# First products, kept input and second batch element's input rearranged in a two-layer mixture-of-experts kernel

## The diff under test

In the start, all of the first `x` tiles go first on SyncE's queue, pair 1 of the input weights next, and pair 0 of the output weights, which ScalarE's queue carried, behind those. ScalarE makes a one-element copy (its table load comes with it) before it issues the first weights, now as one DMA. The first weights' high part is made by VectorE in place of ScalarE. `turn_x` works by half tiles, and the second tile's transposes stand between the first products. `first` goes by kinds: high by high and rest-weight by high for both blocks of a tile, then high by rest of `x`, and iteration 0 has an order of its own (`first_operands`). The first element's raw `x` is copied by ScalarE from PSUM into `mix` (four copies) and stored from there in iteration 1; before, GpSimd added high part and rest again in iteration 6 and one block was held in `x_raw`. The four VectorE transposes of the second element's `x`, which stood at the end of iteration 0, and the five rests that VectorE makes of it, three at the end of iteration 1 and two at that of iteration 2, are spread over iterations 0 to 3. The steps on `gate_vecs` move from iterations 1 to 3 to iterations 5 to 7.

```diff
     X_BATCH = [0, 1, 0, 1]
-    X_MADE = [[X_T1, X_T2, X_T3, X_T4], [X_B11, X_B21, X_B22, X_T2, X_T1, X_T3, X_T4],
+    X_MADE = [[X_T2, X_T3, X_T1, X_T4], [X_B11, X_B21, X_T2, X_T1, X_T3, X_T4, X_B22],
               [X_B11, X_B21, X_T1, X_B22, X_T2, X_T3, X_T4], [X_B11, X_T1, X_B22, X_T2, X_T3, X_B21, X_T4]]
-    LOW_DVE = [[X_T1, X_T2, X_T3, X_T4], [X_B11, X_B21, X_B22, X_T2, X_T1], [X_T3, X_T4], [X_T2, X_T3, X_B21]]
+    LOW_DVE = [[X_T2, X_T3, X_T1, X_T4], [X_B11, X_B21, X_T2, X_T1, X_B22], [X_T3, X_T4], [X_T2, X_T3, X_B21]]
     LOW_POOL = [[], [X_T3, X_T4], [X_B11, X_B21, X_T1, X_B22, X_T2],
...
                         .then_inc(x_loaded[2 * t + h], 16)
-            for j in range(1, J):
+            load_pair(1, share_wi[0], share_wo[0])
+            load_pair_down(0, share_wi[0], share_wo[0])
+            for j in range(2, J):
                 load_pair(j, share_wi[0], share_wo[0])
-                load_pair_down(j, share_wi[0], share_wo[0])
+                load_pair_down(j - 1, share_wi[0], share_wo[0])
+            load_pair_down(J - 1, share_wi[0], share_wo[0])
...
-                if b:
-                    sp.wait_ge(x_back, 4)
-                    sp.dma_start(held_x[1].rearrange("n p t -> p n t"), spill[:, :, :]).then_inc(x_out[1], 16)
-                else:
-                    sp.wait_ge(x_kept, 3)
-                    for i, src in enumerate([back[:, 0, :], back[:, 1, :], x_raw[:, :], back[:, 2, :]]):
-                        sp.dma_start(held_x[0, i], src).then_inc(x_out[0], 16)
+                sp.wait_ge(x_back if b else raw_kept, 4)
+                src = spill[:, :, :] if b else mix[:, 0:TB, :, :].rearrange("p t k n -> p (t k) n")
+                sp.dma_start(held_x[b].rearrange("n p t -> p n t"), src).then_inc(x_out[b], 16)
...
-            def x_as_whole():
-                pool.wait_ge(x_ready_pool[1], len(LOW_POOL[1]))
-                pool.wait_ge(x_ready[1], len(LOW_DVE[1]))
-                for n, op in enumerate([X_B11, X_B21, X_B22]):
-                    pool.tensor_tensor(back[:, n, :], x_hi[:, 0, op, :].bitcast(f32), x_lo[:, 0, op, :].bitcast(f32),
-                                       ALU.add).then_inc(x_kept, 1)
             def mixture(b, o):
...
             weight_sums(0, 1)
+            down_low(0, 0)
             up_low(0, 1)
-            down_low(0, 0)
-            for j in (2, 3, 0):
-                weight_sums(0, j)
             for it in range(NS):
                 if it in UP_SPLIT:
-                    if UP_SPLIT[it][0]:
+                    if it in (0, 3) or it > 4:
                         weight_sums(*UP_SPLIT[it])
                     down_low(*DN_SPLIT[it])
+                if it in (0, 1):
+                    weight_sums(*UP_SPLIT[it + 1])
                 if it in ROWS_SPLIT:
...
                         x_low(1, op)
-                if it == 6:
-                    x_as_whole()
                 if it in MIX:
...
-            def first(blk):
-                c, t = BLOCK[blk]
-                ps = [up_ps[0], up_ps[1], up_ps[2], aux_ps][USED.index(blk)]
+            def turn_x(t, h):
+                pe.wait_ge(x_loaded[2 * t + h], 16)
                 for k in range(DK):
-                    w = 2 * k + c
-                    b, op = [[(0, X_B11), (0, X_B21)], [(1, 0), (0, X_B22)]][t][k]
-                    if blk == "11" and k == 0:
+                    for j in range(2 * h, 2 * h + 2):
+                        mm = pe.transpose(out_ps[t][k][:, j * P:(j + 1) * P], nat_x[:, t, j, k * P:(k + 1) * P],
+                                          ident[:, :])
+                    if h:
+                        mm.then_inc(x_turned, 1)
+            def first(t):
+                blocks = USED[2 * t:2 * t + 2]
+                banks = [[up_ps[0], up_ps[1]], [up_ps[2], aux_ps]][t]
+                x_at = [[(0, X_B11), (0, X_B21)], [(1, 0), (0, X_B22)]][t]
+                for k in range(DK):
+                    b, op = x_at[k]
+                    pe.wait_ge(first_x_hi, 2 * t + k + 1)
+                    if (t, k) == (0, 0):
+                        pe.wait_ge(first_hi, 1)
+                    for blk, ps in zip(blocks, banks):
+                        pe.matmul(ps[:, :], wu_hi[:, J - 1, 2 * k + BLOCK[blk][0], :], x_hi[:, b, op, :],
+                                  start=k == 0, stop=False, skip_group_check=True)
+                    if (t, k) == (0, 0):
                         pe.wait_ge(first_w, 1)
-                    if blk == "11":
-                        pe.wait_ge(first_x, k + 1)
-                    if blk == "22":
-                        pe.wait_ge(first_x, 3 + k)
-                    mm = product(ps[:, :], wu_hi[:, J - 1, w, :], wu_lo[:, J - 1, w, :], x_hi[:, b, op, :],
-                                 x_lo[:, b, op, :], k == 0, k == DK - 1)
-                mm.then_inc(up_done, 1)
+                    for blk, ps in zip(blocks, banks):
+                        pe.matmul(ps[:, :], wu_lo[:, J - 1, 2 * k + BLOCK[blk][0], :], x_hi[:, b, op, :],
+                                  start=False, stop=False, skip_group_check=True)
+                    if t == 0:
+                        turn_x(1, k)
+                for k in range(DK):
+                    b, op = x_at[k]
+                    pe.wait_ge(first_x, 2 * t + k + 1)
+                    for blk, ps in zip(blocks, banks):
+                        mm = pe.matmul(ps[:, :], wu_hi[:, J - 1, 2 * k + BLOCK[blk][0], :], x_lo[:, b, op, :],
+                                       start=False, stop=k == DK - 1, skip_group_check=True)
+                        if k == DK - 1:
+                            mm.then_inc(up_done, 1)
...
                         pe.wait_ge(out_taken[t], evacuated(t, p - 1))
-                if s == 0:
-                    pe.wait_ge(t_made[0], 4 if (blk, k) == ("11", 1) else 3)
+                if s == 0 and blk in ("11", "22"):
+                    pe.wait_ge(raw_kept, {("11", 0): 1, ("11", 1): 2, ("22", 0): 3, ("22", 1): 4}[blk, k])
+                    if blk == "22":
+                        pe.wait_ge(t_made[0], 3)
                 cols = slice(k * P, (k + 1) * P)
...
                     mm.then_inc(down_done, 1)
+            def first_operands():
+                down(0, "11", 0)
+                down(0, "11", 1)
+                down(0, "21", 0)
+                down(0, "21", 1)
+                up(1, "P1")
+                up(1, "P6")
+                down(0, "22", 0)
+                up(1, "P2")
+                down(0, "22", 1)
+                up(1, "P7")
+                down(0, "12", 0)
+                up(1, "P5")
+                down(0, "12", 1)
+                up(1, "P4")
+                up(1, "P3")
...
-            def turn_x(t, k):
-                for j in range(T // P):
-                    if k == 0 and j % 2 == 0:
-                        pe.wait_ge(x_loaded[2 * t + j // 2], 16)
-                    mm = pe.transpose(out_ps[t][k][:, j * P:(j + 1) * P], nat_x[:, t, j, k * P:(k + 1) * P],
-                                      ident[:, :])
-                mm.then_inc(x_turned, 1)
             def turn_y(b, n):
...
             pe.wait_ge(zeros_made, 1)
-            warm(6)
+            warm(5)
             pe.wait_ge(ident_made, 3)
-            for k in range(DK):
-                turn_x(0, k)
-            for k in range(DK):
-                turn_x(1, k)
-            warm(2)
-            first("11")
-            first("21")
-            first("22")
-            first("12")
+            turn_x(0, 0)
+            turn_x(0, 1)
+            warm(1)
+            first(0)
+            first(1)
             for it in range(NS):
+                if it == 0:
+                    first_operands()
+                    continue
                 if it == X_STEP[3] - 1:
...
             def load_first():
-                for k in range(DK):
-                    act.dma_start(stage_up[:, 0, 2 * k:2 * k + 2, :],
-                                  share_wi[0][k * P:(k + 1) * P, 0:2 * P].rearrange("p (f c) -> p f c", c=P))\
-                        .then_inc(up_loaded[0], 16)
-                act.dma_start(stage_dn[:, 0:2, :], share_wo[0][0:2 * P, :].rearrange("(f p) d -> p f d", p=P))\
-                    .then_inc(dn_loaded[0], 16)
+                act.dma_start(stage_up[:, 0, 0:4, :].rearrange("p s c -> p (s c)").rearrange("p (k n) -> p k n", k=DK),
+                              share_wi[0][:, 0:2 * P].rearrange("(k p) n -> p k n", p=P)).then_inc(up_loaded[0], 32)
...
                         act.wait_ge(pair_step, 5 * B)
+                    if b == 0:
+                        act.wait_ge(x_out[0], 16)
                     for k in range(DK):
...
+            def keep_raw(n):
+                t, k = divmod(n, DK)
+                act.wait_ge(x_turned, 2 * t + 2)
+                act.wait_ge(first_x, n + 1)
+                if n == 3:
+                    act.wait_ge(t_made[0], 3)
+                act.copy(mix[:, t, k, :], out_ps[t][k][:, :]).then_inc(raw_kept, 1)
```

(88 more changed lines are left out.)

## The computation

```python
def _dense(x, wi, wo):                       # wi 256 x 1024, wo 1024 x 256
    return jax.nn.relu(x @ wi) @ wo
s0, s1, s2 = (_dense(x, share_wi[i], share_wo[i]) for i in range(3))
out_a, out_b = ...                           # the same with expert type_idx and type_idx + 1
expert_out = out_a * wa + out_b * wb         # wa, wb from a softmax of gate_vecs
g = softmax(relu(gi @ gate_w1) @ gate_w2)    # gi: token 0 of expert_out, s0, s1, s2
x = x + expert_out * g0 + s0 * g1 + s1 * g2 + s2 * g3
h = gelu(x @ fc1_w.T + fc1_b)
x = x + concat(h @ fc2_w.T + fc2_b, h @ experts_w[idx].T + experts_b[idx])
```

## Where the time went without the edit

| what | value |
|---|---|
| time, median of 3 runs | 530.04 us (529.17 to 531.49) |
| profiled execution: own time / span | 528.75 us / 527.0 us |
| PE busy | 508.0 us, 96% of the span, 2243 instructions |
| DVE busy | 366.4 us, 70%, 533 instructions |
| ACT busy | 256.8 us, 49% |
| POOL busy | 247.9 us, 47% |
| chain that ended last, by engine | PE 81%, DVE 5%, issue 2%, ACT 1% |

### Its profile

The page is one execution under the profiler, slowest core; times in us unless marked ns, Lnnn a source line. Parts: engine busy times, 40 slices in busy tenths (PEclk is TensorE's granted clock), DMA queues, the critical chain, the costliest instruction groups (busy, mean ns, idle before and its releaser), DMA issues.

```text
span 527.0 us, 6856 instructions
## 1 busy us (share of the span) xinstructions
PE 508.0 (96%) x2243; PEld 415.7 (79%) x2243; DVE 366.4 (70%) x533; ACT 256.8 (49%) x427; POOL 247.9 (47%) x244
## 2 busy tenths in 40 slices
PE   7998999999999999999999999999999999789996
PEld 6876888888888888888888888888788877667884
DVE  3999766666666676666595667678786779997552
ACT  4555433633433453554333344554474477666562
POOL 2975235631015446546632004677779844763100
PEclk8999999999999999999999999999999999999998
DMA  8661101342322343331210032336311232000013
GB/s 258 143 197 45 69 27 47 119 116 65 70 92 76 105 139 61 121 100 60 66 55 21 0 116 65 121 128 226 126 41 50 90 101 80 1 0 2 0 58 103
DMA packets 63720, 44.26 MB, mean 84 GB/s; under 512 B 33732, under 2 KB 55236, under 8 KB 63684
## 3 DMA queue, kind: packets, MB, share of 16 engines
q1 hardware_dynamic: 63124, 43.29, 27.5%
q10 hardware_dynamic: 560, 0.52, 0.3%
HBM read 30.95 MB, written 12.85 MB: 83 GB/s over the span
## 4 chain that ended last, share of the span: by engine, by line
PE 81%; DVE 5%; issue 2%; ACT 1%; DVEq 0%
PE out_ps L668 14%; PE out_ps L670 14%; PE out_ps L669 14%; PE up_ps L668 13%; PE up_ps L670 12%; PE up_ps L669 12%; DVE hid_lo L1148 2%; DVE c L1134 1%; PE aux_ps L793 1%; DVE mix L1261 1%; DVE u L1134 1%; DVE x_lo L1275 0%; DVE gate_part L1221 0%; ACT L909 0%; ACT stage_up L993 0%
## 5 line engine op out<-in xcount | busy, mean ns | idle before, releaser
L540 POOL TENSOR_TENSOR wu_lo<-stage_up,wu_hi 128x896 fp32r<-128x896 f32 x32 | 76.5, 2390 | 184.9 <-ACT wu_hi L927 184.9
L668 PE MATMUL out_ps<-hid_hi,wd_hi 128*128 128x512 f32 x384 | 150.2, 391 | 0.6 <-DVE hid_lo L1148 0.6
L669 PE MATMUL out_ps<-hid_lo,wd_hi 128*128 128x512 f32 x384 | 149.5, 389 | 0.0
L670 PE MATMUL out_ps<-hid_hi,wd_lo 128*128 128x512 f32 x384 | 149.5, 389 | 0.0
L668 PE MATMUL up_ps<-x_hi,wu_hi 128*128 128x512 f32 x335 | 132.2, 395 | 8.9 <-DVE u L1134 7.6
L1134 DVE TENSOR_TENSOR c<-up_ps,u 128x512 f32<-128x512 f32 x141 | 97.1, 689 | 53.3 <-PE up_ps L670 50.9
L669 PE MATMUL up_ps<-x_lo,wu_hi 128*128 128x512 f32 x335 | 130.7, 390 | 0.0
L670 PE MATMUL up_ps<-x_hi,wu_lo 128*128 128x512 f32 x335 | 130.6, 390 | 0.0
L917 ACT ACTIVATE hid_hi<-c 128x512 fp32r<-128x512 f32 x117 | 74.0, 633 | 103.5 <-DVE c L1134 102.0
L1144 DVE SCALAR_TENSOR_TENSOR hid_lo<-c,hid_hi 128x512 fp32r<-128x512 f32 x117 | 93.5, 799 | 0.2 <-ACT hid_hi L917 0.2
L668 PEld LDWEIGHTS out_ps<-hid_hi,wd_hi 128*128 128x128 f32 x384 | 72.1, 188 | 15.8 <-DVE hid_lo L1148 1.0
(11 more groups left out here) (116 smaller groups left out, 414.4 us busy)
## 6 DMA issues: line engine op xcount, KB each, us to landing
held_share<-spill SPq DMA_DIRECT2D x12, 512.0 KB, 2.8
stage_up<-in_L_cond_expert_wi_dram SPq DMA_DIRECT2D x32, 128.0 KB, 2.6
stage_dn<-in_L_cond_expert_wo_dram SPq DMA_DIRECT2D x16, 256.0 KB, 3.2
back<-held_share SPq DMA_DIRECT2D x12, 256.0 KB, 3.8
stage_up<-in_L_cond_share_wi_dram SPq DMA_DIRECT2D x22, 128.0 KB, 3.6
stage_dn<-in_L_cond_share_wo_dram SPq DMA_DIRECT2D x11, 256.0 KB, 4.6
out_dram<-stage_up SPq DMA_DIRECT2D x8, 256.0 KB, 2.3
spill<-held_share SPq DMA_DIRECT2D x6, 256.0 KB, 3.6
```

The lines of the kernel that those rows point to most:

```text
L540: pool.tensor_tensor(wu_lo[:, j, :, :], stage_up[:, j, 1:8, :], wu_hi[:, j, :, :].bitcast(f32), ALU.subtract).then_inc(wu_ready, 1)
L668: pe.matmul(ps, hi_w, hi_m, start=start, stop=False, skip_group_check=True)
L669: pe.matmul(ps, hi_w, lo_m, start=False, stop=False, skip_group_check=True)
L670: return pe.matmul(ps, lo_w, hi_m, start=False, stop=stop, skip_group_check=True)
```

## Forecast, written ahead of the run

TensorE was taken to bound the kernel, its matmuls the same in number, so only start and stalls could gain: 530.0 - 2.3 (stalls) - 1.3 (start) = 526.4 us, range 523.6 to 528.9 us.

## Timing with the edit

Slower: a run takes 1.1% more time than it did.

The changed kernel takes 535.21 us (median of 4 runs, 534.61 to 536.73) against 529.61 us (526.99 to 531.49) for the kernel before: ratio 1.011, 95% interval 1.0081 to 1.0139. It is slower by 1.1%, where a gain of 3.6 us had been forecast. The profiled execution has a span of 532.1 us (before 527.0 us).

A forecast was written before the change was run, and what follows sets the result against it.

The forecast's parts named there:

- The start: First product begins near 7.6 us in place of 10.33 us; of these 2.7 us only 1.3 us counted as gain.
- its low clock: At the start, earlier products run more of their time at the low clock; granted clock averaged 0.72 over 8 to 14 us.
- The stalls in the first steps: First four steps: TensorE waits 2.2 us for sums, 0.5 us for a rest of x; spreading rests gains 2.3 us.
- The stated way to a slower kernel: First three steps: VectorE falls behind, TensorE waits for sums, 2 us each beyond the gain; about 532.5 us; slower: chance 0.06.

## Review

### Why the prediction was wrong

**The main cause.** The change slows the kernel because it declares a one-element tile of 32 bytes ahead of the hidden blocks that TensorE streams, and so moves them against the weights, which stay (the inputs stay too, but the paragraph on the place below shows that they are not needed for it). In the steps a matmul then starts every 231.4 ns in place of 226.7 ns, a step of 45 matmuls takes 10.41 us in place of 10.20 us, and over some 2,100 matmuls that is 10 us, of which 8.9 us show in the time. With that tile declared last and nothing else altered, the changed kernel took 526.3 us (535.2 us as it is), 0.58% faster than the kernel before (ratio 0.9942, 0.9917 to 0.9966); with an unused tile of that size put in the same place of the kernel before, that one took 536.8 us (ratio 1.0163, 1.0131 to 1.0195).

**The step that failed.** The prediction said that TensorE bounds the kernel, that its matmuls stay the same in number, and that the change can therefore gain only at the start and where TensorE stands still. The number did stay the same in the steps; the time of each did not. The prediction took it for granted that a matmul costs after the change what it cost before, and passed over the declaration of the tile as free. No view of idle time shows this loss: TensorE is 99.7% busy between 300 and 400 us in the changed kernel and 99.8% in the one before, at a granted clock of 1.00 in both, with 435 and 442 matmuls.

**The start: right, its low clock too.** The first product was to begin near 7.6 us in place of 10.33 us and began at 6.92 us. Of this gain only 1.3 us were counted, because products that start earlier were expected to run more of their time at the low clock. In the changed kernel's profile they did: its first four matmuls took 1.78 us (from 6.92 to 8.70 us), and the record of the clock begins at 8.59 us, at 1.00. With the tile declared last they took 1.03 us (from 6.89 to 7.92 us), and the record of the clock begins at 4.85 us, at 1.00, in that execution:

```profile
6.89 0.73 PE L684 MATMUL up_ps<-x_hi,wu_hi 128*128 128x512 f32 x2 [0.23 <-ACT x_hi L1027]
...
7.92 0.60 PE L668 MATMUL out_ps<-ident,mix 128*128 128x128 f32 x4
```

Steps are marked here by ScalarE's copy of a step's first product; the second mark tells what the start gained. It came at 27.74 us before. Of the seven profiled executions with the new order, the three whose clock is on record at 1.00 from 4.9 to 5.0 us on have it at 24.8 to 24.9 us, 2.9 us earlier; the four whose record begins, at 1.00, only at 8.6 to 10.1 us, the changed kernel's own among them, have it at 25.9 to 26.4 us, 1.4 to 1.9 us earlier. So 1.3 us was right for the executions with a late rise and less than half of the gain for the others. What sets the rise was not tested; TensorE's waits for the transfers of x are alike in both kinds (1.0 us in the changed kernel, 1.2 us with the tile last).

**The stalls in the first steps: right.** 2.3 us were to be gained by spreading VectorE's rests of x. With the tile declared last, the fifth mark came at 56.76 us in place of 62.06 us: 5.3 us earlier, 2.9 us of them from the start (in that execution) and 2.4 us from the stalls.

**What was left out of the sum.** Some of this is given back. The steps on the gate vectors, moved to iterations 5 to 7, stand ahead of a sum on VectorE that TensorE waits for. Timeline of the kernel with the tile declared last, ninth step:

```profile
89.38 2.67 POOL L538 TENSOR_TENSOR wu_lo<-stage_up,wu_hi 128x896 fp32r<-128x896 f32 x1 [4.48 <-ACT wu_hi L941]
...
91.83 1.49 DVE L1216 TENSOR_SCALAR pair_w<-pair_exp,pair_inv 128x2 f32<-128x2 f32 x2
...
93.24 0.68 DVE L1166 TENSOR_TENSOR u<-up_ps,u 128x512 f32<-128x512 f32 x1
...
93.97 0.50 PE L654 MATMUL up_ps<-x_hi,wu_hi 128*128 128x512 f32 x1 [0.53 <-DVE u L1166]
```

Two tiny operations take 1.49 us while GpSimd works, the sum comes at 93.24 us, TensorE waits for it, and the step to the ninth mark is 0.83 us longer than in the kernel before (11.03 against 10.20 us). With 0.6 us more at the 36th step and 0.8 us at the 43rd and 44th, which do not belong to the schedule alone (the same schedule with the tile declared first of all lost nothing at the 36th, and from 440 to 460 us the granted clock was 0.83 in this execution and 1.00 in the kernel before), the span ends 3.0 us shorter (524.0 against 527.0 us). So the schedule is worth 2.7 to 3 us by time and span, near the 3.6 us forecast, and the place of the hidden blocks took 8.9 us from it.

**The stated way to a slower kernel** was VectorE falling behind, with TensorE waiting for sums in the first three steps, at about 532.5 us. It did not happen: in the first 70 us TensorE waited 0.6 us for sums, 2.2 us before. The time came out on that side for another reason.

**What of the place counts.** Moves of the hidden blocks by 32, 64 and 128 bytes against the weights and inputs are slow (ten steps of 104.15, 104.71 and 104.41 us), a move by 512 bytes is not (102.00 us), and neither is a move of all tiles together by 32 bytes (102.00 us), which leaves the hidden blocks at the very address that was slow. (Each place was profiled once; the ten executions fall into five at 102.00 us and five at 104.15 to 104.71 us.) Moving only the tiles behind the hidden blocks costs nothing (102.00 us). So their difference from another operand counts, modulo 512 bytes or a part of it over 128 (256 bytes was not tried).

That operand is the weights. Near its end the kernel makes 27 matmuls on hidden blocks in a row, with no input streamed among them. The eighth and the 26th of them, in the kernel before and then in the changed one:

```profile
514.24 0.39 PE L669 MATMUL out_ps<-hid_lo,wd_hi 128*128 128x512 f32 x1
...
518.32 0.39 PE L669 MATMUL out_ps<-hid_lo,wd_hi 128*128 128x512 f32 x1
```

```profile
519.25 0.39 PE L655 MATMUL out_ps<-hid_lo,wd_hi 128*128 128x512 f32 x1
...
523.46 0.39 PE L655 MATMUL out_ps<-hid_lo,wd_hi 128*128 128x512 f32 x1
```

18 matmuls take 4.08 us before (227 ns each) and 4.21 us after (234 ns), although TensorE reads only hidden blocks and weights there. The same 18 start every 227 ns in all five runs at 102.00 us, and every 229 to 234 ns in the other five. And in the kernel before with the inputs moved by 32 bytes (and the hidden blocks by 128), 14 of the first matmuls in a row, which read only inputs and weights, started every 233 ns in place of 226 ns. So a streamed block moved by 32 bytes against the weights is slow, whether it is a hidden block or an input. A weight block is 512 bytes long, a streamed block 2,048; a clash of a streamed read with the load of the next weights would fit, but was not shown. One thing stays open: products of inputs and weights, neither of which moved, slowed as well where products of hidden blocks stood between them (nine matmuls in a row from 23.58 us still started every 231 ns in the changed kernel, while from 11.9 to 14 us, ahead of any hidden block, they started every 227 ns). In the kernel before, the matmuls after an interruption also start 232 ns apart at first (512.85 to 514.24 us) and 227 ns apart from the eighth on; that short runs never get past such a beginning would fit, but was not tested. The Trainium skill, page "TensorE: Matmul & The Clock Gate", section "Step-by-step: what each phase is for", says that streamed operand and weights are read through two independent ports; by that alone no place against each other should cost anything, and these runs differ by 2%. The Trainium skill, page "SBUF — State Buffer", section "Operand start alignment", asks only for a start at a multiple of the element size and says that it speaks of legality and not of speed; the runs put a speed beside it.
